# Layer 2 of a four-layer graph network: strips of summed edge weights in place of weight counts by group

**Profile.** The page is one execution under the profiler, slowest core; times in us unless marked ns, Lnnn a source line. Parts: engine busy times, 40 slices in busy tenths (PEclk is TensorE's granted clock), DMA queues, the critical chain, the costliest instruction groups (busy, mean ns, idle before and its releaser), DMA issues. The chain is left out here.

```text
span 5035.5 us, 98349 instructions
## 1 busy us (share of the span) xinstructions
PE 3523.5 (70%) x35397; PEld 3001.4 (60%) x35397; DVE 2099.6 (42%) x5195; ACT 1144.5 (23%) x1442; POOL 2858.4 (57%) x2925
## 2 busy tenths in 40 slices
PE   2348888599388888888888566666566566665666
PEld 1347777445388888888887544444444444444446
DVE  7988886301755555555554311111111111111115
ACT  0026664100100000001000222222222222222221
POOL 6100000400377777777777577777777777777772
PEclk6559998599599999999998555555555555555555
DMA  3023333276011111111111211111111111111110
GB/s 108 21 59 161 155 168 132 116 305 251 19 26 26 25 25 26 25 25 26 26 26 25 57 40 42 40 41 41 40 41 40 40 42 40 41 40 41 40 40 15
DMA packets 234140, 314.22 MB, mean 62 GB/s; under 512 B 152308, under 2 KB 181318, under 8 KB 227462
## 3 DMA queue, kind: packets, MB, share of 16 engines
q1 hardware_dynamic: 145384, 217.91, 12.2%
q0 software_dynamic: 88672, 95.07, 9.8%
HBM read 215.48 MB, written 97.28 MB: 62 GB/s over the span
## 5 line engine op out<-in xcount | busy, mean ns | idle before, releaser
L660 POOL DMA_INDIRECT msg<-table,idx x2696 | 2596.5, 963 | 868.1 <-issue 856.6
L822 PE MATMUL psum<-onehot,act_in 128*64 128x38 f32 x3232 | 384.6, 305 | 492.8 <-ACT act_in L1110 492.8
L697 POOL TENSOR_TENSOR c<-c,minus_half 128x5 f32<-128x5 f32 (+1 forms) x70 | 89.3, 1290 | 1077.2 <-DVE c L1545 566.6
L896 PE MATMUL psum<-zrows,lo_w 128*128 128x192 bf16 (+1 forms) x6432 | 661.1, 274 | 11.1 <-DVE zrows L1389 9.6
L822 PEld LDWEIGHTS psum<-onehot,act_in 128*64 128x64 f32 x3232 | 355.2, 222 | 523.4 <-ACT act_in L1110 523.4
L896 PEld LDWEIGHTS psum<-zrows,lo_w 128*128 128x128 bf16 x6432 | 632.6, 109 | 28.6 <-issue 8.5
L1459 DVE TENSOR_TENSOR act_in<-psum,msg 128x512 f32<-128x512 f32 x202 | 139.6, 691 | 1108.8 <-DMA msg<-table,idx 1108.8
L947 PE MATMUL psum<-ident,onehot 128*38 128x128 bf16 x1616 | 204.3, 306 | 317.9 <-DVE onehot L1454 317.9
L828 PE MATMUL psum<-Wt,edge_sb 128*128 128x256 f32 x808 | 419.3, 674 | 0.0
L1096 ACT ACTIVATE counts<-psum 128x456 f32<-128x456 f32 (+1 forms) x268 | 128.0, 564 | 1265.4 <-PE psum L917 1249.9
L917 PE MATMUL psum<-counts,xparts 128*64 128x38 f32 x6566 | 399.1, 229 | 0.0
(11 more groups left out here) (205 smaller groups left out, 4944.7 us busy)
## 6 DMA issues: line engine op xcount, KB each, us to landing
adj<-strips_out SPq DMA_DIRECT2D x25, 3136.0 KB, 9.2
strips<-adj SPq DMA_DIRECT2D x25, 3136.0 KB, 16.9
msg<-table,idx POOLq DMA_INDIRECT x2696, 2.4
edge_sb<-in_edge_t SPq DMA_DIRECT2D x202, 128.0 KB, 2.1
idx<-in_src_cols SPq DMA_DIRECT2D x337, 4.0 KB
table<-tab SPq DMA_DIRECT2D x30, 160.0 KB, 2.1
q_win<-q_parts_dram SPq DMA_DIRECT2D x202, 14.2 KB
q_parts_dram<-xparts SPq DMA_DIRECT2D x10, 240.0 KB, 2.5
```

The source lines that it names most:

```text
L660: pool.indirect_dma_start(out=buf[:, t, 0:D], out_offset=None, in_=rows_of, in_offset=bass.IndirectOffsetOnAxis(ap=at[:, t:t + 1], axis=0))\
L822: last = mm(win[b][0:m, :], src[:, t, 0:m], onehot[:, b, t, :], start=t == 0, stop=t == TG - 1)
L896: last = mm(to, lo_w[:, t, p, :], zrows[:, t, HI[q][0] * WS:HI[q][1] * WS], start=t == 0 and p == 0, stop=t == TG - 1 and p == 2, skip_gro ...
```

**Starting point.**

- median of 3 runs: 5037.32 us (5036.95 to 5038.39)
- profiled execution: 5037.38 us, span 5035.5 us
- busy, whole span: PE 3523.5, PEld 3001.4, DVE 2099.6, ACT 1144.5, POOL 2858.4 us
- busy in 1700 to 2100 us (layer 2): PE 343.19, PEld 333.16, DVE 219.52, ACT 38.02, POOL 301.57 us; PE clock 0.91
- busy in 3500 to 4000 us (layer 3): PE 305.11, PEld 241.57, DVE 85.79, ACT 144.08, POOL 374.52 us; PE clock 0.54

**Reference program.**

```python
deg = segment_sum(ew, col)                       # with a loop of weight 1 at each node
dis = where(deg > 0, rsqrt(deg), 0)
norm = dis[row] * ew * dis[col]
out = segment_sum(norm[:, None] * (x @ W.T)[row], col) + b
x = layernorm(x + relu(out))
```

**Patch.** With 6,250 nodes, the first 29 x 128 = 3,712 targets get their sums from strips: for each 128 targets a table of summed weights (128 sources x 49 x 128, fp32) is made from slot lists, which layer 0's preparation now turns and stores beside its own. A unit is 16 targets: 24 bf16 products of 98 columns (three weight parts, eight pairs of targets). Then 49 fp32 products of 128 columns with `xtab` add the strip to `accT`. The last 88 groups (from group 114 on) are gathered, three for each strip and one at the end; weights of their edges that fall below target 3,712 are set to zero. The per-group tables are gone. The preparation no longer makes the combined keys of the tables; it stores five lists instead of three.

```diff
+    QUARTERS = NHS + 4
+    GROUPS_AFTER = (1, 4, 7)
+    PER = len(GROUPS_AFTER)
+    DCUT = QUARTERS * P
+    G0 = (DCUT * n_edges // n_nodes // GE - 4) // 2 * 2
+    NGATH = NG - G0
...
 # SyncE, preparation
             sp.wait_ge(prepared, LISTS)
-            sp.dma_start(comb_dram, comb).then_inc(lists_out, COLS)
             sp.dma_start(rel_dram, dst_rel[:, :]).then_inc(lists_out, COLS)
-            sp.dma_start(lo_dram, src_lo[:, :]).then_inc(lists_out, COLS)
+            sp.wait_ge(slots_kept, NHS // EB + 2)
+            sp.dma_start(slot_w_dram[:, 0:12 * P], slot_w).then_inc(lists_out, COLS)
+            sp.dma_start(slot_w_dram[:, 12 * P:WCUT], slot_w_rest[:, :]).then_inc(lists_out, COLS)
+            sp.dma_start(slot_lo_dram, slot_lo).then_inc(lists_out, COLS)
+            sp.dma_start(slot_at_dram, slot_at).then_inc(lists_out, COLS)
...
 # TensorE, layer 2
-                    def add_up_weights(n):
-                        pe.wait_ge(counted, n + 1)
-                        for t in range(TG):
...
-                            for q in range(4):
...
-                                for p in range(3):
-                                    last = mm(to, lo_w[:, t, p, :], zrows[:, t, HI[q][0] * WS:HI[q][1] * WS],
...
-                    def sum_counted(n):
...
-                        for h in range(NH):
-                            last = mm(cwin_ab[0:D, :], xtab[:, h, :], weight_sums[:, h * W:(h + 1) * W],
-                                      start=h == 0, stop=h == NH - 1)
+                    def make_unit(q, k):
+                        pe.wait_ge(w_marked, (q * 8 + k) * 2 + 2)
+                        pe.wait_ge(w_kept, q * 8 + k + 1)
+                        pe.nop(nofuse=True)
+                        for t in range(8):
+                            to = made_banks[k % 2][:, t // 4, (t % 4) * CW:(t % 4 + 1) * CW]
+                            for p in range(3):
+                                last = mm(to, w_lo[:, k % 2, t // 2, :, t % 2], w_hi[:, k % 2, p, t // 2, :, t % 2],
+                                          start=t % 4 == 0 and p == 0, stop=t % 4 == 3 and p == 2, skip_group_check=True)
+                        last.then_inc(w_made, 1)
+                    def sum_quarter(b, first, last_h):
+                        for h in range(first, last_h):
+                            last = mm(quarter_sum[b], xtab[:, h, :], strips_w[b][:, h, :], start=h == 0, stop=h == NH - 1)
...
-                        add_up_weights(0)
-                        with pe.Fori(0, TRIPLES - 1) as n:
-                            sum_gathered(n, 0)
-                            add_up_weights(n + 1)
-                            sum_gathered(n, 1)
-                            sum_counted(n)
...
+                        for q, b, i, c in quarters(pe):
+                            for k in range(8):
+                                make_unit(q, k)
+                                if k >= 1 and not (isinstance(q, int) and q == 0):
...
+                                    sum_quarter(1 - b, NH * (k - 1) // 7, NH * k // 7)
+                                if k in GROUPS_AFTER:
+                                    n = PER * c + GROUPS_AFTER.index(k)
+                                    sum_gathered(PER * 2 * i + n, n % 2, PER * i + n // 2)
+                        pe.wait_ge(w_kept, QUARTERS * 8 + 2)
+                        pe.wait_ge(quarter_added, QUARTERS)
+                        sum_quarter((QUARTERS - 1) % 2, 0, NH)
+                        for m in range(PER * QUARTERS, NGATH):
+                            sum_gathered(m, m % 2, m // 2)
...
 # ScalarE, layer 2: one copy of 128 x 784 for each unit
+                            for k in range(8):
+                                act.wait_ge(w_made, q * 8 + k + 3)
+                                nc.scalar.activation(
+                                    strips_w[b][:, :, 16 * k:16 * (k + 1)].rearrange("p h (o d) -> p h o d", o=2),
+                                    made_banks[k % 2][:, :, 0:4 * CW].rearrange("p o (d h) -> p h o d", h=NH), copy)\
+                                    .then_inc(w_kept, 1)
...
 # VectorE, layer 2
+                        def mark_unit(q, k):
+                            u, of = q * 8 + k, k % 2
+                            dve.wait_ge(w_made, u + 1)
+                            if not (isinstance(u, int) and u == 0):
+                                dve.wait_ge(w_marked, 2 * u)
+                            tt(w_mark[:, :, :, :], iota_two(CW, 8), across(late_at, u, CW, 8), ALU.is_equal)\
+                                .then_inc(w_marked, 1)
+                            tt(w_lo[:, of, :, :, :], iota_two(P, 8), across(late_lo, u, P, 8), ALU.is_equal)
+                            dve.wait_ge(w_marked, 2 * u + 1)
+                            for p in range(3):
+                                last = tt(w_hi[:, of, p, :, :, :], w_mark[:, :, :, :], across(w_parts[:, p, :], u, CW, 8),
+                                          ALU.mult)
+                            last.then_inc(w_marked, 1)
...
+                        for q, b, _, c in quarters(dve):
+                            peeled = isinstance(q, int)
+                            for k in range(8):
+                                mark_unit(q, k)
+                                if k in GROUPS_AFTER:
...
+                                        add_gathered(n - 1, slot, max(added, 0) if peeled else added)
+                                    mark_weights(n + 1, slot)
+                                if k == 2 and not (peeled and q < 2):
+                                    add_quarter(q - 2, b, q * PER)
```

More of the change, by code:

```diff
@@ L126, in gnn_program @@
     assert NHS % 2 == 1 and CHUNKS % 2 == 0 and NHS % 6 == 1
-    TRIPLES = NG // 3
-    REST = NG % 3
     NH = n_nodes // P + 1
+    QUARTERS = NHS + 4
[4 more added lines that the diff above has]
+    NGATH = NG - G0
+    REST = NGATH - PER * QUARTERS
+    WCUT = QUARTERS * (P // SUB)
+    WSTRIPS = -(-WCUT // P)
+    assert REST >= 1 and G0 > 0 and QUARTERS % 2 == 1 and DCUT < n_nodes
     CW = SUB * NH
     assert 4 * CW <= 512 and HS == 32 * 8
[L133 to L140, removed]
     ctx = ExitStack()
@@ L256, in gnn_program, with sb_weighed @@
             msg = sb_late("msg", [P, 2, TG, D + 2])
+            onehot = sb_late("onehot", [P, 2, TG, W])
+            rel_w = sb_late("rel_w", [P, TG])
+            with ExitStack() as weighed:
+                def sb_weighed(name, shape, dt=F32):
+                    return weighed.enter_context(nc.sbuf_tensor(name, shape, dt))
+                strip_w1 = sb_weighed("strip_w1", [P, NH * P])
+                w_parts = sb_weighed("w_parts", [P, 3, WCUT], BF16)
+                w_lo = sb_weighed("w_lo", [P, 2, 4, P, 2], BF16)
+                w_mark = sb_weighed("w_mark", [P, 4, CW, 2], BF16)
+                w_hi = sb_weighed("w_hi", [P, 2, 3, 4, CW, 2], BF16)
             act_in = sb_late("act_in", [P, 2, TG, D])
@@ L259, in gnn_program @@
             q_win = sb_late("q_win", [W, 2, 3 * D], BF16)
-            onehot = sb_late("onehot", [P, 2, TG, W])
             onehot16 = sb_late("onehot16", [P, 2, TG, W], BF16)
             onehot_t = sb_late("onehot_t", [W, 2, GE], BF16)
[L263 to L269, removed]
+        XT = front[0:D, :]
+        strips_w = [t.rearrange("p (h d) -> p h d", d=P) for t in (front[:, 0:NH * P], strip_w1[:, :])]
+        slot_w, slot_lo, slot_at = edge_i[:, 0:12 * P].bitcast(F32), slot_t[:, 0:WCUT], slot_t[:, NHS * P:NHS * P + WCUT]
+        late_w, late_rel = strip_w1[:, 0:WCUT], strip_w1[:, WCUT:WCUT + NGATH * TG]
+        late_lo, late_at = same_edge_i[:, :].bitcast(BF16)[:, 0:WCUT], same_src[:, 0:WCUT]
         q_rows = act_in[:, 1, :, :]
@@ L277, in gnn_program @@
         ell3 = ell[:, :, :].rearrange("p k (s c) -> p k s c", c=3)
-        comb = edge_i[:, :].bitcast(F32)
+        behind = ell_m[0:1, :, :].rearrange("p k s -> p (k s)")[:, 0:SLOTS * 3]
         ell_f = ell_bf[:, :, :, :].rearrange("p a k s -> p (a k s)").bitcast(F32)
@@ L297, in gnn_program @@
         win = [bank[b][:, 0:W] for b in range(2)]
-        cwin_ab = bank[2][:, 0:W]
-        count_banks = [pair[q // 2][:, 512 * (q % 2):512 * (q % 2) + (HI[q][1] - HI[q][0]) * W] for q in range(4)]
+        late_win = [pair[0][:, 512 * b:512 * b + W] for b in range(2)]
+        quarter_sum = [pair[1][0:D, 512 * b:512 * b + P] for b in range(2)]
         zed = [bank[2 + b][:, :].rearrange("p (t d) -> p t d", t=TG) for b in range(2)]
@@ L309, in gnn_program @@
         slot_banks = [[psum[:, 512 * n:512 * (n + 1)].bitcast(BF16)[:, 0:EB * P] for n in two] for two in ((1, 2), (3, 7))]
+        weight_banks = [pair[0][:, 512 * b:512 * (b + 1)] for b in range(2)]
         rec_banks = [[psum[:, 512 * n:512 * (n + 1)] for n in three] for three in ((1, 2, 3), (5, 6, 7))]
@@ L441, in gathered_groups, with quarters @@
         def gathered_groups(eng, layer):
-            uses = 2 * TRIPLES + REST if layer == 2 else NG
```

(146 more changed lines are left out.)

125 lines of the change are left out of this document (28 added, 97 removed).

**Estimate beforehand.** GpSimd's gathers were to set layer 2's pace, with TensorE level or just above: 5,037 - 1,408 (old gathers) + 940 (strips at 32 to 33 us) + 25 (tail, stores, weight splitting) = 4,595 us, range 4,540 to 4,695.

**Effect.** The edit saved 8.2% of the run time.

The changed kernel takes 4625.1 us (median of 4 runs, 4624.19 to 4627.75) against 5037.16 us; the ratio is 0.9183, 95% interval 0.917 to 0.9195. The profiled execution took 4624.19 us, its span is 4622.4 us.

What follows compares the result with a forecast made beforehand.

Steps and rivals of the forecast that it cites:

- Gathers set the pace: Layer 2: GpSimd's gathers bound it at 1.304 us each; 135 groups (1,408 us) become 88 (918 us), so 490 us go.
- The pace of the gathers that are left: Layer 2: the 88 remaining groups keep the old interval, 10.43 us a group, 31.3 us a strip, 918 us in all.
- a way to 4,640 us or more: Layer 2: gathers slowed by the busier VectorE, or TensorE at 34 us a strip, give 4,640 to 4,690 us.
- TensorE, sized at 29 to 34 us a strip: Layer 2, a strip: unit products 13.1 us, fp32 products 12 to 17, scatters 3.9; level with the gathers or just above.
- The size guessed for the fp32 products: Layer 2, TensorE: each of the 49 fp32 products of 128 columns takes 0.25 to 0.34 us, 12 to 17 us in all.
- VectorE, sized at 25 us a strip: Layer 2: units 21 us a strip, 25 with masks and adds; off the path unless GpSimd's traffic slows it.
- 25 us for the tail, the stores and the splitting of weights: Added outside layer 2's strips: about 10 us for the last strip's product, perhaps 5 for list stores and weight splitting.
- The way to slower: Layer 2: TensorE's clock falls from 9 tenths to 5, a strip about 60 us, kernel about 5,400 us; chance of slower 0.04.

**Why the prediction was right.**

The prediction was 4,595 us, range 4,540 to 4,695; the kernel took 4625.1 us. The main cause: GpSimd's gathers set the pace of layer 2 before and after, and the change makes 704 of them instead of 1,080. From first to last gather layer 2 takes 988.0 us instead of 1407.6, and that is the whole gain (419.6 us there, 413.1 us net).

- **Gathers set the pace: right, and shown for the changed kernel.** With one tile of eight left out of each gathered group (616 gathers) it took 4514.56 us. With two thirds of TensorE's unit products left out it took 4624.87 us: no change. For the kernel before it is read from its trace alone, where a gather every 1.304 us fills a stretch of 1,200 us.
- **The pace of the gathers that are left: the term that was mis-sized.** The prediction gave the 88 gathered groups 918 us at the old interval, and put 940 us in its sum: 32 to 33 us a strip instead of the gathers' 31.3, since TensorE, at 29 to 34 us, was level with them. But 704 gathers at 1.403 us are 988 us, 70 more than at the old interval and 48 more than in the sum. Gathers slowed by VectorE were named only as a way to 4,640 us or more, in one range with TensorE at 34 us a strip. The runs showed that it was VectorE: a gather that starts under a mark (one of the VectorE instructions that make the inputs of the unit products, with both its inputs in SBUF) ends 0.82 us after that mark, and takes 0.94 us where VectorE is idle. With the marks made for three strips only, the mean gather fell from 1,081 to 954 ns and the time to 4553.34 us. With the marks unchanged in number, size and length, but one input taken from PSUM, it fell to 959 ns and 4545.95 us.
- **On that wait** the Trainium skill, "SBUF — State Buffer", section "Who interferes with whom", says that a VectorE instruction with two SBUF inputs contends with a GpSimd instruction that reads SBUF, and that the order of issue decides which of the two is blocked; the traces agree, with 1.12 and 1.32 us, against 0.94, for gathers that came second. The same section recounts a probe in which tensor_tensor didn't stall a DMA of GpSimd's; the gathers here, which read their indices from SBUF, were stalled by it, and the measurement decides.
- **TensorE, sized at 29 to 34 us a strip: just under the low end.** By the trace after, 192 unit products at 235.4 / 3986 = 0.059 us are 11.3 us, 49 fp32 products at (141.4 + 134.3) / 1018 = 0.271 us are 13.3 us (two records each), three scatters at 78.9 / 62 = 1.27 us are 3.8 us: 28.4 us beside 33.7 us of gathers. The size guessed for the fp32 products (0.25 to 0.34 us) held.
- **VectorE, sized at 25 us a strip: right in size, wrong in its effect.** The marks took 460.6 us for 166 units, 2.77 us each, 22.2 us a strip, beside some 3.7 us of masks and adds. VectorE was not the engine that others waited for longest; but the prediction put it off the path unless GpSimd's traffic slowed it, and left out of its sum the direction that the runs show: VectorE's marks slow GpSimd, which is on the path.
- **25 us for the tail, the stores and the splitting of weights: too much.** Only 15 of the 25 us had a reason in the prediction (10 for the last strip, 5 for stores and splitting). Outside the gathers of layer 2 the difference is +12.6 - 3.3 - 2.7 = +6.6 us. The 12.6 us, before layer 2's first gather, are mostly something that the prediction did not name: the preparation became 8 us shorter, and layer 0's strips 18.4 us longer, with three new standstills of VectorE of 9.9 us each.
- **So the total came within 30 us of 4,595 partly by errors that cancel, which is luck:** 48 us too few for the gathers, 18 us too many for the rest.
- **The way to slower (TensorE's clock at 5 tenths in layer 2) didn't come:** the granted clock is 0.87 between 1700 and 2100 us, with 28 us of products a strip.

Not settled: why VectorE stands still at the restart of layer 0's loop, whose code wasn't changed. The trace after has two transfers of 8 KB marked "instruction", on DMA queue 14, in each of the three standstills (at 462.6 and 466.0 us in the first), and the trace before has none on that queue at those restarts. That points to the loading of instructions, but no run shows that it is the cause.

**What to carry to other kernels.**

Where GpSimd's indirect gathers set the pace, count the gathers, and then look at what VectorE will run at their start: a gather that starts under a tensor_tensor with both inputs in SBUF waits for its end. Here that cost 0.12 to 0.13 us a gather on average (1,081 ns against 959 and 954), some 9% of the interval. The one remedy tried was to read one operand from PSUM, which left the instructions as long as they were and brought nearly all gathers back to their undisturbed 0.95 us. It is shown for the time alone: that run multiplied the weights with a counting row in place of the mark, so its sums are not the layer's, and how a correct kernel would bring an operand of the weight products into PSUM was not tried. An engine with slack isn't free when its instructions hold up the engine that has none.

**What the runs showed of the hardware that was not expected.**

- A gather of 128 rows takes 0.94 us where VectorE is idle at its start (160 gathers, none over 0.95 us). One that starts with 0.15 us or more left of a VectorE tensor_tensor with two SBUF inputs ends 0.82 us after it (262 of 267 gathers, up to 1.42 us in all). A mark that begins 0.15 us behind the gather doesn't lengthen it (0.94 us); but with less than 0.05 us left of one mark, 11 gathers waited for the end of the next, and took up to 1.46 us.
- In the kernel before, a tensor_scalar of 784 elements, bf16 from f16, held gathers up in the same way (46 of 47 ended 0.80 to 0.84 us after it).
- The same bf16 tensor_tensor of 784 elements takes 564 ns with one input in PSUM and 568 ns with both in SBUF; of 1,024 elements 680 and 690 ns.
- A loop of VectorE whose own code was unchanged gained a 9.9 us standstill at each of three restarts (0.3 us before); all four variants of the changed kernel show it too, at 9.86 to 9.89 us.
